# A recurrence with a routed mixture of experts beside it: long steps, row reads and the halves of late pairs

**Trace summary.** One profiled execution on the slowest core, in us unless ns is written; L12 is line 12 of the kernel. 1 busy time (PEld: TensorE's weight loads), 2 busy tenths in 40 slices (PEclk: granted clock), 3 DMA queues, 4 the chain that ended last, 5 costly groups with the idle time before them and its releaser, 6 DMA issues.

```text
span 813.0 us, 37981 instructions
## 1 busy us (share of the span) xinstructions
PE 719.7 (89%) x15155; PEld 599.0 (74%) x15155; DVE 442.9 (54%) x2555; ACT 480.2 (59%) x2839; POOL 142.1 (17%) x134
## 2 busy tenths in 40 slices
PE   6544554599999999999999999999999999999994
PEld 3333333388888888888888888888888888888994
DVE  4776867545454545454454545455554545456552
ACT  5777778545565655555555656565555656565552
POOL 1010110202113120211120120203011131314233
PEclk7555555599999999999999999999999999999998
DMA  4776776601111111111111110112111111112221
GB/s 129 202 205 189 202 196 186 203 16 29 23 33 32 18 36 20 35 25 28 26 36 23 25 34 16 36 23 39 20 29 23 31 28 23 31 18 43 33 31 25
DMA packets 35616, 48.78 MB, mean 60 GB/s; under 512 B 5713, under 2 KB 22097, under 8 KB 35409
## 3 DMA queue, kind: packets, MB, share of 16 engines
q1 hardware_dynamic: 27200, 36.53, 16.5%
q0 software_dynamic: 7968, 9.58, 8.1%
q10 hardware_dynamic: 272, 0.26, 0.1%
HBM read 35.57 MB, written 12.88 MB: 60 GB/s over the span
## 4 chain that ended last, share of the span: by engine, by line
PE 72%; DMA 4%; issue 2%; DVE 2%; SPq 1%; ACT 1%; POOLq 0%; DVEq 0%; POOL 0%; ACTq 0%
PE bank L605 26%; PE bank L482 17%; PE bank L627 13%; PE bank L636 7%; PE bank L508 5%; DMA expert_rows<-rows,slot 2%; DMA xrow<-expert_rows 1%; PE bank L576 1%; PE bank L584 1%; PE bank L441 1%; SPq L387 1%; DVE halves L1196 0%; SPq L388 0%; DMA out<-y_sb,place_now 0%; DVE arena L1131 0%
## 5 line engine op out<-in xcount | busy, mean ns | idle before, releaser
L1196 DVE TENSOR_TENSOR halves<-bank,halves 128x4 f16<-128x4 f32 x1024 | 166.7, 163 | 324.1 <-ACT bank L865 310.8
L865 ACT ACTIVATE bank<-bank 128x4 f32<-128x4 f32 x1024 | 161.9, 158 | 282.6 <-PE bank L482 269.1
L482 PE MATMUL bank<-halves,wh_hi 128*128 128x4 f16 x4016 | 256.8, 168 | 73.2 <-DVE halves L1196 71.6
L482 PEld LDWEIGHTS bank<-halves,wh_hi 128*128 128x128 f16 x4016 | 170.9, 98 | 183.6 <-DVE halves L1196 135.0
L636 PE MATMUL bank<-wh_hi 128*128 128x256 f16 (+3 forms) x777 | 184.9, 243 | 0.0
L508 PE MATMUL bank<-halves,wh_lo 128*128 128x4 f16 x1984 | 184.3, 165 | 0.0
L859 ACT ACTIVATE halves<-bank 128x4 f16<-128x4 f32 x1024 | 173.9, 170 | 2.5 <-PE bank L496 2.4
L605 PE MATMUL bank<-x_T,w_hi 128*128 128x128 f16 (+1 forms) x1856 | 154.1, 206 | 1.0 <-DVE arena L1124 1.0
L627 PE MATMUL bank<-arena,w_hi 128*128 128x128 f16 (+1 forms) x1600 | 139.7, 208 | 0.0
L605 PE MATMUL bank<-x_T,w_lo 128*128 128x128 f16 (+1 forms) x928 | 137.5, 206 | 0.0
L605 PE MATMUL bank<-arena,w_hi 128*128 128x128 f16 (+1 forms) x1344 | 128.5, 211 | 0.7 <-issue 0.7
(11 more groups left out here) (149 smaller groups left out, 1055.2 us busy)
## 6 DMA issues: line engine op xcount, KB each, us to landing
arena<-w_all SPq DMA_DIRECT2D x96, 256.0 KB, 3.0
xrow<-expert_rows SPq DMA_DIRECT2D x82, 66.0 KB
early<-xT SPq DMA_DIRECT2D x17, 128.0 KB, 2.7
expert_rows<-pad SPq DMA_DIRECT2D x8, 132.0 KB, 3.2
expert_rows<-rows,slot POOLq DMA_INDIRECT x64
out<-y_sb,place_wide POOLq DMA_INDIRECT x30
out<-y_sb,place_now POOLq DMA_INDIRECT x20, 3.1
arena<-wh_in ACTq DMA_DIRECT2D x1, 256.0 KB, 4.2
```

What stands on the lines that cost most here:

```text
L482: mm = pe.matmul(dst, w, mv, start=False, stop=False, skip_group_check=True)
L865: act.activation(h32[:, 4 * (tt % 2):4 * (tt % 2) + 4], preact(n), ACT.Tanh, scale=1 / SCALE).then_inc(s_h32, 1)
L1196: v.tensor_tensor(lo[:, i, :, B * tt:B * tt + B], h32[:, 4 * (tt % 2):4 * (tt % 2) + 4].rearrange("p (c b) -> p c b", c=2), hi[:, i, :, B ...
```

**Timings so far.**

| what | value |
|---|---|
| median of 3 runs | 814.56 us (813.75 to 814.77) |
| the profiled execution, its time and its span | 814.74 us, span 813.0 us |
| PE busy | 719.7 us (89%) |
| 10.60 to 150.00 us | PE busy 71.10 of 139.40 us, clock 0.50 |
| 160.00 to 176.00 us | PE busy 15.09 of 16.00 us, clock 0.86 |
| 176.00 to 737.00 us | PE busy 558.08 of 561.00 us, clock 1.00 |
| 767.00 to 794.00 us | PE busy 26.96 of 27.00 us, clock 1.00 |
| 803.00 to 813.00 us | PE busy 0.00 of 10.00 us |
| ScalarE's split of Wx (line 899) | starts at 5.58 us, idle 2.75 us before it, until the bias has landed |
| two steps around a block's slot copies (line 1034) | the chain's PE products start at 324.96 and again at 326.44 us |

**Reference program.**

```python
xW = jnp.einsum('ntd,dh->nth', x, Wx) + b
def step(prev_h, xw_t):
    next_h = jnp.tanh(xw_t + prev_h @ Wh)
    return (next_h, next_h)
...
logits = x_flat @ gate_w.T
top_v, top_i = jax.lax.top_k(logits, K)            # K = 2 of E = 8
probs = jax.nn.softmax(top_v)
...
hidden = silu(x_flat @ wge.T) * (x_flat @ wue.T)   # per expert
acc + we[:, None] * (hidden @ wde.T)
...
return x + ffn(recurrence(x, h0, Wx, Wh, b))
```

**Modification.**

- `chain_products` joins the low part of one step and the high part of four steps ahead in one product in every step; where the two lie in opposite order in memory, the moving operand is read with a negative step. Before, these steps had two products each.
- The filler starts 12 steps ahead of the pairs with 5 units per step; the first six pair steps have 16 units, not 24.
- Row numbers of a pair are read into registers before the wait for scatters.
- The slot copies of a block go to ticks 20 and 21, the token update stays in tick 19; the scatters of the first half wait for one copy less.
- The bias is loaded from ScalarE's queue, ahead of Wh, with a semaphore of its own.
- From pair 35 on, `pair_apart` replaces `whole_pair`: each half has its own PSUM banks, copy, turn and weighing, and the down groups stand between the gate and up groups.

```diff
-UNITS, FIRST_UNITS, FIRST_STEPS = 16, 24, 6
+UNITS, RAMP_UNITS, RAMP_STEPS = 16, 5, 12
...
+            def rows_of(p):
+                return [sp.value_load(row_now[0:1, half:half + 1], min_val=0, max_val=E * REGION - R)
+                        for half in range(2)]
...
             def load_pair(p, groups):
+                sp.wait_ge(s_row, p + 1)
+                at = rows_of(p)
                 sp.wait_ge(s_sc, scattered(groups))
-                sp.wait_ge(s_row, p + 1 if fixed(p) else set_count)
...
+                load_rows(at)
...
+            def two(cols, at, to, flip):
+                step = abs(to - at)
+                if flip:
+                    return cols[:, max(at, to):min(at, to) - 1:-step, :]
+                return cols[:, min(at, to):max(at, to) + 1:step, :]
...
-                if p >= 0:
-                    keep_warm(free_cols(o), (FIRST_UNITS if n < START + FIRST_STEPS else UNITS) - units)
+                if n >= START - RAMP_STEPS:
+                    keep_warm(free_cols(o), (RAMP_UNITS if n < START else UNITS) - units)
...
+            def pair_apart(p, j, between=nothing):          # TensorE
+                ea, eb = 2 * j, 2 * j + 1
+                both(p, 0, ea, 0)
+                between(0)
+                if fixed(p) and p == APART:
+                    for m in range(2):
+                        turn_y(p - 1, m)
+                else:
+                    turn_y_half(p - 1, 1)
+                both(p, 0, ea, 1)
+                between(1)
+                both(p, 1, eb, 0)
+                between(2)
+                down(p, 0, ea, 0, 0, ALL)
+                both(p, 1, eb, 1)
+                down(p, 0, ea, 1, 0, ALL)
+                for part in range(2):
+                    turn_x(p + 1, part)
+                down(p, 1, eb, 0, 0, ALL)
+                turn_y_half(p, 0)
+                down(p, 1, eb, 1, 0, ALL)
...
+            def pair_apart(p):                              # ScalarE
...
+                silu(p, 1, 1)
+                hidden_hi(p, 1, 1)
+                copy_yT_half(p, 0)
+                for part in range(2):
+                    x_out(p + 1, part)
+                weigh_half(p, 0)
+                copy_yT_half(p, 1)
...
+            def pair_apart(p, jobs=nothing):                # VectorE
+                times_up(p, 0, 0)
+                if fixed(p) and p == APART:
+                    shift(p - 1, 0)
+                shift(p - 1, 1)
+                hidden_lo(p, 0, 0)
...
+                times_up(p, 1, 0)
+                shift(p, 0)
...
                 if tick == 19:
                     done(19)
                     op(v.tensor_scalar(tok[:], tok[:], float(STEPS), None, ALU.add))
+                if tick in (20, 21):
+                    half = tick - 20
                     v.wait_ge(s_rows, g * 4 + 4)
-                    for half in range(2):
-                        op(v.tensor_copy(slot[:, half, :], st[half * R:(half + 1) * R, 2:4]))
+                    op(v.tensor_copy(slot[:, half, :], st[half * R:(half + 1) * R, 2:4]))
...
-                pool.wait_ge(s_rt, RT * blk)
+                pool.wait_ge(s_rt, RT * blk - 1 + half)
```

More of the change, by code:

```diff
@@ L34 @@
 TANH_AT, RANK_AT, X_HI_AT = 12, 14, 22
-TICKS = 19
+TICKS = 21
 FIRST = 32
@@ L113, in scatter_steps @@
     def scatter_steps(blk):
-        n = blk * STEPS + TICKS + 1 + late(blk)
+        n = blk * STEPS + TICKS - 1 + late(blk)
         if blk == NBLK - 1:
@@ L250, in build @@
         p_y = bank[5][:, 0:H]
+        p_yT_halves = (bank[6][:, 0:2 * P], bank[0][:, 0:2 * P])
+        p_y_halves = (bank[2][:, 0:H], bank[1][:, 0:H])
         p_x = bank[5][:, 256:512].bitcast(F16)
@@ L259, in build @@
         p_last_cnt = bank[0][:, 64:64 + E]
-        s_wx = sem("wx_and_bias_in")
+        s_wx = sem("wx_in")
+        s_b = sem("bias_in")
         s_wh = sem("wh_in")
@@ L339, in expert, with apart @@
             return (p + WIDE_FIRST) % E if wide(p) else 2 * (p % (E // 2)) + half
+        APART = DYN - 1
+        def apart(p):
+            return not fixed(p) or p >= APART
         def parts(p):
@@ L364, in _ @@
             sp.dma_start(xt, xT[:, :, 0:P]).then_inc(s_x, 16)
-            sp.dma_start(b_sb[:], bias).then_inc(s_wx, 16)
             sp.dma_start(h0[:], h0T).then_inc(s_h0, 16)
@@ L377, in load_chunk, with load_rows, load_listed @@
                 sp.dma_start(stage[:, c % RING], w_cols[:, c * CHUNK:(c + 1) * CHUNK]).then_inc(s_st[c % RING], 16)
+            def rows_of(p):
+                return [sp.value_load(row_now[0:1, half:half + 1], min_val=0, max_val=E * REGION - R)
+                        for half in range(2)]
+            def load_rows(at):
+                for half in range(2):
+                    sp.dma_start(xrow[half * R:(half + 1) * R, :],
+                                 rows_dram[bass.ds(at[half], R), :]).then_inc(s_xrow, 16)
             def load_pair(p, groups):
+                sp.wait_ge(s_row, p + 1)
+                at = rows_of(p)
                 sp.wait_ge(s_sc, scattered(groups))
-                sp.wait_ge(s_row, p + 1 if fixed(p) else set_count)
-                if not fixed(p) or p > 0:
-                    sp.wait_ge(s_xtp, 2 * p if fixed(p) else turned_count)
-                    sp.wait_ge(s_tk, 3 * p if fixed(p) else taken_count)
-                for half in range(2):
-                    row = sp.value_load(row_now[0:1, half:half + 1], min_val=0, max_val=E * REGION - R)
-                    sp.dma_start(xrow[half * R:(half + 1) * R, :], rows_dram[bass.ds(row, R), :]).then_inc(s_xrow, 16)
+                if p > 0:
+                    sp.wait_ge(s_xtp, 2 * p)
+                    sp.wait_ge(s_tk, 3 * p)
+                load_rows(at)
+            def load_listed(p):
+                sp.wait_ge(s_sc, scattered(NBLK))
+                sp.wait_ge(s_row, set_count)
+                sp.wait_ge(s_xtp, turned_count)
+                sp.wait_ge(s_tk, taken_count)
+                load_rows(rows_of(p))
             sp.wait_ge(s_prep, 5)
@@ L424, in _ @@
             with sp.Fori(DYN + 1, end + 1) as p:
-                load_pair(p, NBLK)
+                load_listed(p)
                 sp.reg_add(set_count, set_count, 1)
@@ L458, in next_xw @@
                 return max(min(each, 12 - done), 0)
-            def pair_cols(at, to):
-                return half_cols[:, min(at, to):max(at, to) + 1:max(at, to) - min(at, to), :], at < to
+            def two(cols, at, to, flip):
[3 more added lines that the diff above has]
+                return cols[:, min(at, to):max(at, to) + 1:step, :]
             def at_half(h, k, n):
@@ L466, in at_half @@
                 return ((blk % 2 * 2 + h) * 2 + k) * STEPS + t
[L468 to L471, removed]
             def chain_products(n):
@@ L476, in chain_products @@
                 for k in range(2):
-                    mv, mv_order = pair_cols(at_half(0, k, n - 1), at_half(1, k, n + LEAD - 1))
+                    from_lo, from_hi = at_half(0, k, n - 1), at_half(1, k, n + LEAD - 1)
                     for m in range(2):
-                        dst, dst_order = bank_pair(n, m)
+                        to_lo, to_hi = column(n) // B + m, column(n + LEAD) // B + m
                         w = wh_hi[:, k, m * P:(m + 1) * P]
-                        if ahead and mv_order == dst_order:
-                            mm = pe.matmul(dst, w, mv, start=False, stop=False, skip_group_check=True)
-                            continue
                         if ahead:
[L485 to L489, removed]
+                            cols = xw[bank_of(n)][:].rearrange("p (c b) -> p c b", b=B)
+                            dst = two(cols, to_lo, to_hi, False)
+                            mv = two(half_cols, from_lo, from_hi, (from_lo < from_hi) != (to_lo < to_hi))
+                        else:
+                            dst, mv = preact(n)[:, B * m:B * m + B], half_cols[:, from_lo, :]
+                        mm = pe.matmul(dst, w, mv, start=False, stop=False, skip_group_check=True)
                 return mm
@@ L586, in turn_y, with turn_y_half @@
                     mm.then_inc(s_yb, 1)
+            def turn_y_half(p, half):
+                pe.wait_ge(s_yt, 2 * p - APART + half + 1)
+                pe.wait_ge(s_y, parts(p) + half - 1)
+                for m in range(2):
+                    mm = pe.transpose(p_y_halves[half][:, m * P:(m + 1) * P], yT[:, m * P:(m + 1) * P], ident32[:])
+                mm.then_inc(s_yb, 1)
             def gate_up(p, half, e, up, g, n0, n1):
@@ L614, in down @@
                 if n0 == 0:
-                    if half == 0 and g == 0 and (not fixed(p) or p):
+                    if g == 0 and apart(p):
+                        pe.wait_ge(s_yt, 2 * p - APART + half - 1 if not fixed(p) or p > APART else APART)
+                    elif half == 0 and g == 0 and p:
                         pe.wait_ge(s_yt, p)
@@ L626, in down @@
                     col = GU + (first + c) * H + m * P
```

(81 more changed lines are left out.)

**Forecast.** TensorE was taken to set the pace almost throughout, so only longer steps, startup and end could give time back: 1.6 + 2.3 + 1.1 + 1.2 + 0.7 + 2.5 + 0.2 = 9.6 us, so about 805 us, between 801.5 and 809.5.

**After the run.** Run time went down by 1.1%.

The changed kernel took 806.45 us (803.95 to 807.44, 4 runs) against 814.66 us (813.75 to 816.0): a ratio of 0.9893, 95% interval 0.9867 to 0.992. Run again, unaltered, it took 805.5 us against 815.18 us: 0.9886, interval 0.9868 to 0.9903. It is 8.2 to 9.7 us faster.

What follows compares the result with a forecast made beforehand.

Steps and rivals of the forecast that it cites:

- The step that sized it at 2.3 us: Pair row loads: reading row numbers before the scatter wait takes roughly 0.9 us off the path, saving 2.3 us.
- The two steps that sized them: Recurrence steps: split products at block boundaries, about 0.07 us excess each, give 1.1 us; spreading slot copies sixteen times, 1.2 us.
- The ramp: First pair steps at half clock, seven taking 6.89 us: the gentler ramp recovers about 1.6 of 2.0 us.
- The startup: Start of the kernel: taking the bias off the first wait starts the recurrence about 0.7 us earlier.
- The end: Last two serial adds: with halves apart the first is ready about 2.5 us earlier, saving 2.5 us.
- the order in the loop: Tail loop body: product count stays the same, so reordering inside it was given 0.2 us.
- The way to be slower: Six tail pairs: VectorE waits for serial adds, TensorE stalls about 1.5 us each, ramp fails; about 818 us, slower 0.04.

**Why the prediction was right in total and wrong in its parts.**

The forecast was 805 us, between 801.5 and 809.5; measured were 806.45 and 805.5 us, against 814.66 and 815.18 before. That shorter steps, an earlier start and an earlier last add make the kernel faster held, but that their sum came out is in part luck. The three edits to the steps of the recurrence (row numbers read ahead of a wait, split products joined, slot copies spread over two steps) were put at 4.6 us in all; with the three undone the kernel took 813.8 us, 7.3 to 8.3 us more. The gentler filler, the bias load and the new end were put at 5.0 us; changed by themselves, as in that same kernel, they left 813.8 us, 0.9 to 1.4 us less than before, and the interval of the ratio (0.9972 to 1.0004) reaches over 1. Terms that were too small and terms that were too large made up for each other.

- **The main cause: row numbers read ahead.** The step that sized it at 2.3 us took the five waits of one profile of the kernel before (3.5 us) as its measure. With the numbers read after the wait again and all else changed, the kernel took 812.77 us against 805.5 and 806.45: 6.3 to 7.3 us. With the old products and slot copies in place as well, late reads cost 4.2 us (813.8 against 809.56). The mechanism was right: the path from a scatter's landing to the load of a pair's second half lost about 1.2 us (1.99 to 0.82), where the step had 0.9. What the step missed is that the late landings move when other edits change the program. A scatter beside which 16 KB of instructions were fetched landed after up to 4.19 us, one without after 2.27 to 2.42. The scatter of step 649 took 3.2 to 3.5 us in the three profiles with the old products and slot copies and 2.3 in the five with the new; the one of step 961 took 2.3 with the old and 3.0 to 3.5 with the new. The profile with late reads in the otherwise changed kernel had six waiting steps, 7.4 us over in all, and after one of them the clock fell to half rate for about 3 us.
- **Split products and slot copies.** The two steps that sized them, 0.07 us each at block boundaries and 0.08 us at sixteen pairs of steps, gave 1.1 and 1.2 us. The trace of before has 16 steps that are 0.10 us too long and 12 that are about 0.145, 1.6 and 1.7 us; putting both back cost 3.1 to 4.1 us, though only 1.0 us where the late row reads were put back too. Fixed work in a fixed step adds up as it stands, as far as nothing else moves with it.
- **The ramp.** The forecast was that a gentler filler, begun ahead of the pairs, recovers 1.6 us at the first pair steps. These steps did shrink, from 1.44 to 1.01 us, but because each carries 16 units of filler and tiles instead of 24. The filler ahead of them raised TensorE's busy time from 4.76 to 6.73 of 8 us, and the clock stood at 0.50 through that stretch with it and without; it rose 3.0 us after the first pair step, where it rose 2.6 us after it before the change. The first 16 pair steps together were 2.1 us over the usual length before and 0.8 to 1.7 in the seven profiles after: 0.5 to 1.3 us. Leaving the filler ahead of the pairs out gave 807.59 us; the difference is no clearer than the scatter of the runs.
- **The startup.** Forecast 0.7 us, because the bias no longer holds the first wait. The recurrence began 1.2 and 0.8 us earlier in two executions of the changed kernel, and not at all (10.59 us against 10.61) in the one without the filler ahead of the pairs, which leaves the start alone: with the bias out of the way, TensorE's own products at the start set it, as told below.
- **The end.** Forecast 2.5 us because the first half's add is ready earlier, and 0.2 us from the order in the loop. The first of the last two adds starts 0.6 instead of 2.4 us after the last down product, 1.8 us, in all six profiles with the halves apart. The order in the loop gave nothing that shows: the five gaps between the pairs of the tail come to 47.5 to 48.4 us, where they were 47.6. From the last step to the end it is 70.2 to 71.3 us instead of 72.6, and putting the old tail back alone cost 1.4 to 2.4 us. Part of that stretch is not the tail's: its start, up to the first turn of rows, is 10.6 to 10.8 us with the new products and slot copies, with the old tail too, and 11.5 to 11.8 with the old ones.
- **The way to be slower** (VectorE waiting for the serial adds, 1.5 us of TensorE per pair) did not come about: pairs grew by 0.1 us on average, from 9.5 to 9.6.

What stays open: the parts undone one by one come to more than the whole gain (6.3 + 3.1 + 1.4 = 10.8 us at the least, against 8.2 to 9.7). The excess lies in the steps, as late row reads and old products with old slot copies cost 9.4 to 11.4 us singly and 7.3 to 8.3 together. That the moved instruction fetches make this difference is argued from the profiles; no run moved them alone. The kernel before showed only 2.9 us of row waits in its one profile, and how much it waits there in other executions was not measured.

**What to carry to other kernels.**

Anything that an engine's queue can read before it waits belongs ahead of the wait: a register read after a semaphore lies on the path of every transfer behind it. Size such a term by what the path gets shorter at each place, and not by the waits that the profile of the kernel before shows, since an edit elsewhere can move the instruction fetches, and with them the late landings, to other places. Undo edits together as well as singly: their prices need not add up. In a recurrence of a thousand steps, work of 0.10 to 0.15 us that recurs in 28 steps came to 3.3 us, more than the 1.8 us of the earlier last add.

**What the runs showed of the hardware.**

A scatter of 64 rows took 2.27 to 4.19 us from issue to landing at the same place of the schedule, and the instruction fetches beside it go with the difference. Where a packet of 16 KB of instructions started 0.86 to 1.69 us after the issue (29 of 72 scatters), the scatter landed 0.98 to 1.18 us after that packet's end; where none started between 0.1 and 1.8 us (29), it landed after 2.27 to 2.42 us. The gather of the rows goes the same way. The second load of the pair at step 971 landed after 3.66 and 3.81 us in the two profiles where such a packet started 1.34 and 1.79 us after its issue, the changed kernel's first and the one with the old tail, and after 2.09 and 2.18 us in the changed kernel's second profile and the one without the filler ahead of the pairs, where none did in that time. Only in the first two did TensorE wait there, for about 1 us.

With the row numbers read late again, one wait of TensorE for rows, in a step that took 3.05 us, was followed by a fall of the clock from 1.00 to 0.50 about 2 us after the wait had ended, although TensorE was by then busy again; from 351.0 to 354.2 us the granted clock was 0.51. That wait cost 1.0 us more than its own length. It need not be so: with the three step edits undone, TensorE was as idle (2.17 us busy from 344 to 348 us, against 2.21 from 347 to 351 here) and the clock stayed at 1.00.

When the clock first rises is not a property of the program. In the changed kernel it rose at 4.30 us in one profile and at 5.46 in the other. In the first, the products at the start that only warm the engine ended at 6.3 us; in the run without the filler ahead of the pairs it rose at 7.07 us, and the same products, issued at the same time, held TensorE 1.4 us longer. TensorE's timeline of that run:

```profile
1.53 6.14 PE L734 MATMUL bank<-all 128*128 128x512 f16 x15
...
7.51 0.88 PE L465 MATMUL bank<-early 128*128 128x64 f16 x24
```

and of the changed kernel:

```profile
1.53 4.78 PE L734 MATMUL bank<-all 128*128 128x512 f16 x15
...
6.32 0.88 PE L465 MATMUL bank<-early 128*128 128x64 f16 x24
```

The 24 products on the path wait behind them in the engine's own queue. The Trainium skill, "TensorE: Matmul & The Clock Gate", section "What's actually happening", says that the same kernel can warm up after different numbers of products in different runs; the traces agree, with a first rise at 4.30 and 5.46 us in the two profiles of the changed kernel and between 3.78 and 7.07 us in all eight.
